# Masked key copies of the later head groups moved from ScalarE to GpSimd, in a two-layer AdaLN transformer kernel

## The chip, the cores and the metric

The kernel runs on 8 cores of one Trainium2 chip, one batch element of x (512 x 128) per core, with no exchange between the cores. The metric is the device time of the slowest core, in microseconds (us). The engines are called TensorE (PE in the rows; PEld is its weight load), VectorE (DVE), ScalarE (ACT), GpSimd (POOL) and SyncE (SP, which only starts transfers here).

## The reference, cut to what matters

```python
h = layernorm(x) * (1 + ca) + sa
x = x + ga * causal_attention_with_alibi(h)      # 16 heads of 8 channels, 512 positions
h = layernorm(x) * (1 + cb) + sb
x = x + gb * moe(h)                              # 8 experts, 2 chosen
h = layernorm(x) * (1 + ca') + sa'
x = x + ga' * attention(h)                       # 8 heads of 16 channels, 512 positions
h = layernorm(x) * (1 + cb') + sb'
x = x + gb' * fp4_ffn(h)
```

The part at issue is in both attentions: for every head h, scores = Q_h K_h^T, softmax over the keys, times V_h.

## The kernel before, in words

One program runs four stages in turn: causal attention "a", a mixture of experts, full attention "c", and a quantized feed-forward network. The work of an attention is written as one list of tasks, (kind, numbers), that all engines walk through in the same order; each engine does its part of a task and passes over tasks in which it has none. So the order of the list is the order of every engine's queue. The lists are made by `Attention.tasks` (L85) with a small planner of credits (1.2 given for each score tile, a T costs 1.0), and `adaln_two_layers` (L1422) puts further tasks between by hand.

Heads are worked on in groups, called tiles in the code: 4 tiles of 4 heads in "a" (`per` = 4), 4 tiles of 2 heads in "c". In the 128 rows of a tile each head has a block of its own. For a tile s:

- K (L504): TensorE makes the keys of the whole tile in one PSUM bank. Q: the same for queries.
- KE (s, i) (L618): for head i, ScalarE reads the bank with a per-partition factor `hot` that is 1 in the head's block and 0 elsewhere (in "c" also with a bias `k_rows`), and writes a 128 x 512 masked copy to `head_keys`, a ring of 12 copies. The last copy of a tile releases the bank; the others count up `keys_ready`. Those for tiles 1 to 3 are spread over the score tiles of the tile before (`keys_made`, L142, and the list `between`).
- S (s, n, i) (L518): TensorE multiplies all queries of the tile by the masked keys of one head, for 128 query rows; VectorE takes the row maxima (L704 in "a" with the mask added, L707 in "c"). There are 12 S in a tile of "a" and 8 in one of "c".
- MP (L709): VectorE splits the maxima in two parts (L717, L719) once all S of the tile are read; M: TensorE turns them round (L531), VectorE adds them to the queries (L723).
- T (h, u) (L535): TensorE makes the transposed scores of head h, ScalarE takes their exponential (L642) into `pt`. In "a" GpSimd sets what lies above the diagonal to zero (L778, counted in `masked`); this is one task for T(4g+3, u) of each group g.
- PV (g, kb) (L548): TensorE multiplies four heads' exponentials by V (L564), after waiting on `masked` in "a".
- OT: the sums are turned back and divided.

TensorE's queue takes the tasks strictly in order, so a PV that waits for a mask holds up the S and T behind it. GpSimd's queue in "a" also holds pieces of the expert weights: LOW (L1688, four of them after S(1,0,0), behind a wait for the maxima of tile 0), HIGHP (L1661), W3H (L1672) and W3L (L1678). Around the change it reads, in the order of the list:

```
tile 0 ... [KE 1,0] [KE 1,1] [KE 1,2] [KE 1,3]
tile 1 ... LOW 0, 1, 2, 3, T 3,0, [KE 2,0] [KE 2,1] [KE 2,2], T 3,1, [KE 2,3]
tile 2 ... T 3,2 (two masks), HIGHP 4, LOW 4, HIGHP 5, LOW 5, T 7,0, HIGHP 6, LOW 6, W3H 0,
           [KE 3,0] [KE 3,1] [KE 3,2] [KE 3,3], T 7,1
tile 3 ... T 7,2 (two masks), HIGHP 7, LOW 7, W3H 1, ...
```

A bracket is where a KE of the list stands; GpSimd does nothing there before the change. In the second layer's attention its queue is empty.

`Clock.keep` (L254) puts multiplications by zero on TensorE, with no use but to keep it busy (L258); their numbers stand in the table `self.keep`. A wait is an instruction of its own, `engine.wait_ge(semaphore, value)`; many of them repeat one that the engine has already passed, as in S, which waits for queries and keys in each of its 12 or 8 steps, and in MP, which waits for every S of the tile.

Of the kernel before, what the change touches and what calls it, by code (L numbers as in the profile page):

```python
# [7 lines left out]
F32R = mybir.dt.float32r  # L8
# [26 lines left out]
class Attention:  # L35
# [8 lines left out]
    def __init__(self, name, heads, causal):  # L44
        self.name, self.heads, self.causal = name, heads, causal
        self.dk = D // heads
        self.rows = 2 + 3 * self.dk + (2 if causal else 0)
        self.block = 28 if causal else 64
        self.per = 4 if causal else 2
        assert self.rows <= self.block  # L50
        self.used = self.per * self.block
        self.tiles = heads // self.per
        self.groups = heads // 4
        self.scale = 1.0 / math.sqrt(self.dk)

# [342 lines left out]
class AttentionPhase:  # L398


    def __init__(self, nc, sb, sem, att, shared, w):
# [8 lines left out]
        self.sem = {n: sem(f"{name}_{n}") for n in (  # L410
            "masked", "keys_ready", "hn_ready", "high_ready", "max_chain", "max_ready", "t_ready", "p_ready",
            "pv_ready", "ot_ready", "rec_ready")}
# [31 lines left out]
    def tensor(self, pe, kind, *k):  # L444
# [3 lines left out]
        dk = att.dk  # L448
        if kind == "MP" and not att.causal and k[0] == att.tiles - 1:
            slot = self.slot("M", *k)  # L450
            slot.wait_free(pe)
            sh["clock"].keep(pe, slot.bank, 3 * BANK)
        if kind in self.KINDS:
            slot = self.slot(kind, *k)
            bank = slot.bank
            if kind == "HT":
                sh["clock"].keep(pe, pv, att.keep["HT1" if k[0] else "HT"])
                pe.wait_ge(sem["hn_ready"], k[0] + 1)
                wait_all(pe, w["ident_ready"])
            if kind in ("QB", "KB"):  # L460
                if kind == "KB" and k[0] == 0:
                    sh["clock"].keep(pe, pv, att.keep["KB"])
                self.slot("HT", *k).wait_read(pe)
                wait_all(pe, w["qk_ready"])
            if kind in ("Q", "K"):

                if k[0] == 0:
                    sh["clock"].keep(pe, pv, att.keep[kind])
# [5 lines left out]
            if kind == "S":  # L474
                first = att.causal and k == (0, 0, 0)
                sh["clock"].keep(pe, pv, 4 * BANK if first else att.keep["S"][k[0]])
            if kind == "M":
                if k[0] in (0, att.tiles - 1) and att.keep["M" if k[0] else "M0"]:
                    slot.wait_free(pe)
                    sh["clock"].keep(pe, bank, att.keep["M" if k[0] else "M0"])  # L480
                pe.wait_ge(sem["max_ready"], k[0] + 1)
            if kind == "OT":
                if not att.causal and k[0] == att.groups - 1:
                    slot.wait_free(pe)
                    sh["clock"].keep(pe, bank, att.keep["OT"])
                pe.wait_ge(sem["ot_ready"], att.copies * (sum(k) + 1))
# [105 lines left out]
    def scalar(self, act, kind, *k):  # L592
# [19 lines left out]
        if kind == "Q" and k[0]:  # L612

            slot = self.slot(kind, *k)
            slot.wait_ready(act)
            nc.scalar.activation(sh["qs"][:, k[0], :], slot.bank, ACT.Identity, bias=w["q_rows"][:, k[0]:k[0] + 1])\
                .then_inc(slot.read, 1)
        if kind == "KE":  # L618

            s, i = k  # L620
            slot, h = self.slot("K", s), s * att.per + i
            if h >= HEAD_KEYS:
                act.wait_ge(sem["t_ready"], self.transposed(h - HEAD_KEYS, len(att.units) - 1) + 1)
            if i == 0:
# [41 lines left out]
    def vector(self, dve, kind, *k):  # L666
# [571 lines left out]
class Fp4Phase:  # L1238
# [27 lines left out]
    def tensor(self, pe, kind, k, n=0):  # L1266
# [5 lines left out]
        if kind == "XT":  # L1272
            if k:
                self.shared["clock"].keep(pe, self.shared["pv"], 20 * BANK)
            self.quantize_x.wait_done(pe, k)
# [12 lines left out]
        if kind == "TR":  # L1288
            if k == self.HB:
                self.shared["clock"].keep(pe, self.shared["pv"], 4 * BANK)  # L1290
            self.quantize_hid[k % self.HB].wait_done(pe, k // self.HB)
# [129 lines left out]

def adaln_two_layers(nc, i, out):  # L1422
    L0, L1 = Attention("a", 16, True), Attention("c", 8, False)
    turned = [("HT", 0), ("HT", 1)]
# [14 lines left out]
    for (head, unit), tasks in split.items():  # L1439
# [19 lines left out]
    for step in norm[1][4:]:  # L1459
# [3 lines left out]
    c_tasks += [*one[:4], ("GV", 3), ("TR", 0), one[4], ("TR", 1), *two[:3], one[5], *two[3:5], *one[6:], ("DN", 0),  # L1463
                ("X", 0), ("TR", 2), ("DF", 1), *two[5:], ("TR", 3), ("DN", 1), ("X", 1)]
    FP4_KINDS = ("F1", "XT", "GU", "GV", "FQ", "TR", "DF", "DN", "X")

    with ExitStack() as ctx:
# [3 lines left out]
        def sem(n):  # L1471
# [19 lines left out]
            "parts": sb("parts", [P, 2, 2, S], F32R), "maxparts": sb("maxparts", [P, 2, TB, P], F32R),  # L1491
            "qs": sb("qs", [P, 4, S], F32R),
            "ot": sb("ot", [P, S]), "rec": sb("rec", [P, 16]), "attn": sb("attn", [P, TB, D]),
# [155 lines left out]
        @block.gpsimd  # L1649
        def _(pool):  # L1650
            def zeros(n, phase):
                dk = phase.att.dk
# [45 lines left out]
            for kind, *k in a_tasks:  # L1698
# [9 lines left out]
                elif kind == "W3L":  # L1708
                    low_down(pool, *k)
                elif kind == "T":  # L1710
                    A.gpsimd(pool, kind, *k)
# [33 lines left out]
            for kind, *k in c_tasks:  # L1745
                if kind in FP4_KINDS:
                    fp4.gpsimd(pool, kind, *k)

        @block.vector
        def _(dve):  # L1750
            blocks = range(TB)

# [116 lines left out]
        @block.tensor  # L1869
        def _(pe):  # L1870
            for kind, *k in a_tasks:
                if kind in ("MC", "MOD"):
                    slot = Slot(slots, "a", kind, *k)
                    if kind == "MC":
                        clock.keep(pe, sh["pv"], L0.keep["MC"])
                    slot.wait_free(pe)
# [120 lines left out]
```

## Time and profile before

| | |
|---|---|
| median of 3 runs | 220.96 us (220.73 to 220.98) |
| the profiled execution's own time | 219.86 us |
| its span, slowest core (core 3) | 218.1 us |
| spans of all cores | 215.7 to 218.1 us |
| mean granted TensorE clock | 0.997 on cores 0 to 2, 0.982 to 0.984 on cores 3 to 7 |
| share of the span busy: TensorE, VectorE, ScalarE, GpSimd | 90%, 71%, 53%, 39% |
| of TensorE's busy time, the multiplications by zero (L258) | 36.6 of 197.3 us |
| first layer's attention | about 7 to 74 us |
| second layer's attention | about 142 to 192 us |

The profile is of one execution, seen on the slowest core: from the first to the last instruction there are 218.1 us, and the execution's own time has 1.8 us around that. "Busy" counts only computing instructions, not waits. A row of the timeline gives the start and the duration in us, the engine, the line of the kernel, the operation, what is written and read, and how many of its kind follow one another; in brackets stands how long the engine was idle before it and what ended that.

### The profile page before, as it was taken

The page shows a single profiled execution, that of the slowest core. Times are in us where ns is not written, and L with a number is a line of the kernel's source. Part 1 is how long each engine was busy: PE and PEld are TensorE (multiplying, and loading weights), DVE is VectorE, ACT ScalarE, POOL GpSimd, SP SyncE. Part 2 cuts the span into 40 slices and gives each one's busy share as a digit, 9 for nine tenths or more (in the row PEclk, how much of TensorE's full clock was granted, in tenths as well). Part 3 has the DMA queues.
Part 4 walks back from the last instruction along what each step waited for, and adds up shares of the span by engine and source line. Part 5 has one row for each costly group of instructions (what it writes and reads, how often), then busy time and mean ns, then how long its engine had stood idle before and what let it go on. Part 6 is the DMA issues. An engine that isn't in the chain of part 4 may idle for free.

```text
span 218.1 us, 3267 instructions; the slowest of 8 cores (215.7 to 218.1 us)
## 1 busy us (share of the span) xinstructions
PE 197.3 (90%) x982; PEld 118.6 (54%) x982; DVE 155.9 (71%) x456; ACT 115.5 (53%) x225; POOL 85.2 (39%) x100
## 2 busy tenths in 40 slices
PE   7999789989988889999999998977989999998773
PEld 2545466456645437776677684444546445263453
DVE  0558877658776576899699854955988666459892
ACT  2664987585765534545535354056098575451340
POOL 8100483976567344778799942310000001001000
PEclk9999999999999999999999999999999998899799
DMA  4699920000000054056990000000000000000001
GB/s 112 136 240 315 301 66 0 3 0 0 2 5 0 3 106 138 3 100 109 239 225 5 0 0 3 0 2 0 2 0 3 0 0 0 3 0 0 0 7 46
DMA packets 9087, 11.85 MB, mean 54 GB/s; under 512 B 2839, under 2 KB 5847, under 8 KB 9070
## 3 DMA queue, kind: packets, MB, share of 16 engines
q1 hardware_dynamic: 8350, 10.85, 20.2%
q10 hardware_dynamic: 720, 0.79, 1.4%
q8 instruction: 9, 0.15, 0.3%
q14 instruction: 8, 0.07, 0.1%
HBM read 11.35 MB, written 0.28 MB: 53 GB/s over the span
## 4 chain that ended last, share of the span: by engine, by line
PE 63%; DVE 16%; ACT 12%; issue 4%; DMA 2%; POOL 1%; ACTq 0%; DVEq 0%
PE banks L904 11%; PE banks L545 9%; PE banks L564 8%; PE banks L527 6%; PE banks L943 4%; PE banks L509 4%; ACT a_pt L642 3%; PE banks L258 3%; DMA X<-in_x 2%; ACT a_head_keys L629 2%; PE banks L580 2%; PE banks L1305 2%; ACT c_pt L642 1%; PE banks L531 1%; PE banks L1887 1%
## 5 line engine op out<-in xcount | busy, mean ns | idle before, releaser
L258 PE MATMUL banks<-zeros_bf 128*128 128x512 bf16 x138 | 36.6, 399 | 1.4 <-POOL zeros_bf L1691 1.4
L704 DVE CUSTOM_DVE_ANT_0 last_weights<-banks,mask 128x256 bf16<-128x256 f32 (+2 forms) x64 | 28.3, 488 | 9.8 <-PE banks L527 9.3
L642 ACT ACTIVATE a_pt<-banks 128x384 f32<-128x384 f32 (+1 forms) x48 | 23.5, 533 | 4.8 <-PE banks L545 4.3
L707 DVE TENSOR_REDUCE c_negmax<-banks 128x1 f32<-128x512 f32 x32 | 20.6, 684 | 5.3 <-PE banks L527 5.3
L258 PEld LDWEIGHTS banks<-zeros_bf 128*128 128x128 bf16 x138 | 13.6, 102 | 17.5 <-issue 5.6
L306 POOL TENSOR_TENSOR f_rstd<-f_mv,power 128x2 f32<-128x2 f32 x2 | 1.5, 727 | 53.3 <-DVE f_mv L292 53.3
L642 ACT ACTIVATE c_pt<-banks 128x512 f32<-128x512 f32 x32 | 17.7, 600 | 7.7 <-PE banks L545 7.2
L545 PE MATMUL banks<-qs,a_head_keys 128*128 128x256 f32 (+2 forms) x64 | 18.3, 349 | 2.8 <-ACT a_pt L642 1.7
L1688 POOL TENSOR_TENSOR w_low<-w_raw,w_high 128x704 fp32r<-128x704 f32 x8 | 13.4, 1698 | 17.3 <-DVE maxparts L719 17.0
L527 PE MATMUL banks<-a_head_keys,qs 128*128 128x256 f32 (+2 forms) x64 | 19.8, 363 | 0.2 <-issue 0.2
L904 PE MATMUL banks<-moe_y_high,w_high 128*128 128x512 f32 x44 | 18.5, 421 | 0.2
L904 PE MATMUL banks<-moe_y_low,w_high 128*128 128x512 f32 x44 | 17.4, 396 | 0.0
L904 PE MATMUL banks<-moe_y_high,w_low 128*128 128x512 f32 x44 | 17.3, 394 | 0.0
L1168 POOL TENSOR_TENSOR qs<-moe_u,parts 128x512 fp32r<-128x512 f32 x11 | 15.2, 1382 | 3.3 <-ACT parts L1004 3.2
L1104 DVE TENSOR_TENSOR moe_u<-moe_u,banks 128x512 f32<-128x512 f32 x22 | 14.8, 672 | 1.9 <-PE banks L904 1.8
L545 PEld LDWEIGHTS banks<-qs,a_head_keys 128*128 128x128 f32 x64 | 10.5, 188 | 9.1 <-ACT a_pt L642 7.3
L545 PE MATMUL banks<-qs,c_head_keys 128*128 128x512 f32 x32 | 13.9, 474 | 1.7 <-ACT c_pt L642 1.6
L527 PE MATMUL banks<-c_head_keys,qs 128*128 128x512 f32 x32 | 13.9, 454 | 0.4 <-issue 0.3
L778 POOL TENSOR_SCALAR_AFFINE_SELECT a_pt<-a_pt 128x512 f32<-128x512 f32 x14 | 8.8, 637 | 13.4 <-ACT a_pt L642 13.4
L1164 POOL TENSOR_TENSOR moe_u<-moe_u,moe_rows 128x512 f32<-128x512 f32 x9 | 12.4, 1386 | 3.5 <-DMA moe_rows<-moe_share_dram 3.5
L527 PEld LDWEIGHTS banks<-a_head_keys,qs 128*128 128x128 f32 x64 | 10.9, 189 | 4.3 <-issue 3.4
L997 ACT ACTIVATE banks<-banks 128x512 f32<-128x512 f32 x13 | 7.6, 582 | 10.2 <-PE banks L904 10.2
(247 smaller groups left out, 410.0 us busy)
## 6 DMA issues: line engine op xcount, KB each, us to landing
moe_rows<-moe_share_dram SPq DMA_DIRECT2D x8, 256.0 KB, 9.3
w_raw<-in_W1T SPq DMA_DIRECT2D x2, 704.0 KB, 11.5
w_raw<-in_W2T SPq DMA_DIRECT2D x2, 704.0 KB, 14.9
moe_rows<-moe_share_dram SPq DMA_DIRECT2D x4, 192.0 KB, 8.2
w_raw<-in_W3P SPq DMA_DIRECT2D x1, 704.0 KB, 16.1
w_single<-in_W3S SPq DMA_DIRECT2D x1, 704.0 KB, 17.1
wv_wide<-in_Wv SPq DMA_DIRECT2D x1, 512.0 KB, 5.0
moe_rows<-moe_share_dram SPq DMA_DIRECT2D x4, 128.0 KB, 10.1
```

Source lines behind the costliest of these rows:

```text
L258: self.nc.tensor.matmul(bank[:, 0:n], self.zeros[:, 0:P], self.zeros[:, 0:n], start=True, stop=True)
L527: last = nc.tensor.matmul(bank[:, c:c + att.keys(q)], qs[:, s, q * P:(q + 1) * P], self.head_keys(h)[:, 0:att.keys(q)], start=True, stop=True)
L545: last = nc.tensor.matmul(bank[:, c:c + S - first], self.head_keys(h)[:, kb * P:(kb + 1) * P], qs[:, s, first:S], start=True, stop=True)
L564: last = nc.tensor.matmul(pv[rows:rows + SPARE, first:S], self.vaug[:, kb, 4 * g + h, :], pt[:, g % 2, h, c:c + S - first], start=kb == 0, ...
L642: nc.scalar.activation(sh["pt"][:, g % 2, h % 4, start:start + width], self.transposed_bank(n)[0][:, 0:width], ACT.Exp)\
L704: last = nc.vector.tensor_tensor_reduce(sums, bank[:, c:c + keys], sh["mask"][:, S - keys:S], 1.0, LOWEST, ALU.add, ALU.max, top)
L707: last = nc.vector.tensor_reduce(top, bank[:, c:c + keys], AX.X, ALU.max)
L904: last = nc.tensor.matmul(out[:, c % 3, :], weight[:, k, c * P:(c + 1) * P], y[:, :], start=p == 0, stop=p == 2)
L1104: nc.vector.tensor_tensor(self.u_tile(c), self.u_tile(c), self.gate[:, c % 3, :], ALU.mult)\
L1164: self.nc.gpsimd.tensor_tensor(self.u_tile(c), self.u_tile(c), self.row_tile(self.row[c]), ALU.mult)\
L1168: self.nc.gpsimd.tensor_tensor(self.low_tile(c), self.u_tile(c), self.high_tile(c).bitcast(F32), ALU.subtract)\
L1688: nc.gpsimd.tensor_tensor(m["low"][:, :, cols], m["raw"][:, :, cols], m["high"][:, :, cols].bitcast(F32), ALU.subtract).then_inc(ready["lo ...
```

## The change

It takes the KE tasks of tiles 1 to 3 out of both lists (those of tile 0 stay) and puts two kinds in their places. KC (s): ScalarE copies the bank once, without factor, to a new 128 x 512 buffer `keys` in SBUF, and this releases the bank. KP (s, i): GpSimd multiplies `keys` by the head's `hot` (in "c" it also adds `k_rows`) into `head_keys` and counts up the new semaphore `later_keys`, on which S waits for tiles 1 to 3. KC stands where KE (s, 0) stood and KP (s, i) where KE (s, i) stood. There is one buffer, so KC of tiles 2 and 3 waits for the KPs of the tile before. The wait for the ring of 12 copies moves from KE to KP.

The multiplications by zero become tasks WARM of the list, in the same places and numbers as before. A wrapper `Once` around every engine drops a wait whose value that engine has already waited for, and MP waits for the last S of its tile alone.

```diff
+class Once:
+    def __init__(self, engine):
+        self.engine, self.seen = engine, {}
+
+    def wait_ge(self, semaphore, value):
+        if self.seen.get(semaphore.name, 0) < value:
+            self.seen[semaphore.name] = value
+            self.engine.wait_ge(semaphore, value)
...
@@ tensor
-            if i == att.per - 1:
+            if s:
+                pe.wait_ge(sem["later_keys"], (s - 1) * att.per + i + 1)
+            elif i == att.per - 1:
                 self.slot("K", s).wait_read(pe)
             else:
-                pe.wait_ge(sem["keys_ready"], s * (att.per - 1) + i + 1)
+                pe.wait_ge(sem["keys_ready"], i + 1)
...
@@ scalar
+        if kind == "KC":
+
+            s = k[0]
+            slot = self.slot("K", s)
+            slot.wait_ready(act)
+            if s > 1:
+                act.wait_ge(sem["later_keys"], (s - 1) * att.per)
+            nc.scalar.activation(sh["keys"][:, :], slot.bank, ACT.Copy).then_inc(slot.read, 1)
         if kind == "KE":
 
             s, i = k
             slot, h = self.slot("K", s), s * att.per + i
-            if h >= HEAD_KEYS:
-                act.wait_ge(sem["t_ready"], self.transposed(h - HEAD_KEYS, len(att.units) - 1) + 1)
...
@@ vector, MP
-            for tile in att.score_tiles:
-                self.slot("S", s, *tile).wait_read(dve)
+            self.slot("S", s, *att.score_tiles[-1]).wait_read(dve)
...
@@ gpsimd
+        if kind == "KP":
+
+            att, (s, i) = self.att, k
+            h, w, keys = s * att.per + i, self.w, self.shared["keys"]
+            if i == 0:
+                self.slot("K", s).wait_read(pool)
+                wait_all(pool, w["hot_ready"])
+            if h >= HEAD_KEYS:
+                pool.wait_ge(self.sem["t_ready"], self.transposed(h - HEAD_KEYS, len(att.units) - 1) + 1)
+            hot = w["hot"][:, i:i + 1]
+            if att.causal:
+                last = self.nc.gpsimd.tensor_scalar(self.head_keys(h), keys[:, :], hot, None, ALU.mult)
+            else:
+                last = self.nc.gpsimd.tensor_scalar(self.head_keys(h), keys[:, :], hot, w["k_rows"][:, i:i + 1], ALU.mult,
+                                                    ALU.add)
+            last.then_inc(self.sem["later_keys"], 1)
...
+def later_keys(tasks, warm):
+    out = []
+    for task in tasks:
+        out += [("WARM", n, *((("PV",) if to is None else to))) for at, n, to in warm if at == task]
+        if task[0] == "KE" and task[1]:
+            out += [("KC", task[1])] * (task[2] == 0) + [("KP", *task[1:])]
+        else:
+            out.append(task)
+    return out
```

## Rows read from the trace of the kernel before

**Rows 1.** The page: busy time of the engines; then windows: PE, PEld, DVE, ACT, POOL busy.

```profile
PE 197.3 (90%) x982; PEld 118.6 (54%) x982; DVE 155.9 (71%) x456; ACT 115.5 (53%) x225; POOL 85.2 (39%) x100
...
24.70:36.90 12.20, 11.40 (x70) 7.45 (x68) 8.96 (x40) 10.61 (x21) 7.88 (x6) 1.00 0.29 88
36.90:50.00 13.10, 11.91 (x77) 7.26 (x71) 8.51 (x38) 8.61 (x18) 10.06 (x11) 1.00 0.00 1
...
158.00:167.00 9.00, 7.99 (x31) 4.92 (x30) 7.83 (x14) 7.56 (x14) 0.00 (x0) 1.00 0.01 2
```

**Rows 2.** The chain that ended last, in time: start us, us, what.

```profile
30.87 0.69 ACT a_head_keys L629
```

**Rows 3.** ScalarE groups by shape: a masked copy, a plain copy, the second layer's.

```profile
L629 ACT ACTIVATE a_head_keys<-banks,a_hot 128x512 fp32r<-128x512 f32 x16 | 10.6, 697 | 2.8 <-PE banks L512 2.3 <-issue 0.4
...
L631 ACT ACTIVATE c_head_keys<-banks,c_hot 128x512 fp32r<-128x512 f32 x8 | 6.1, 783 | 1.9 <-PE banks L509 1.9
...
L654 ACT ACTIVATE ot<-banks 128x512 f32<-128x512 f32 x3 | 1.8, 600 | 4.3 <-PE banks L564 4.3
```

**Rows 4.** GpSimd timeline, 24 to 52 us: start us, us; idle before in brackets.

```profile
24.69 6.66 POOL L1688 TENSOR_TENSOR w_low<-w_raw,w_high 128x704 fp32r<-128x704 f32 x4 [16.99 <-DVE maxparts L719]
31.28 0.66 POOL L778 TENSOR_SCALAR_AFFINE_SELECT a_pt<-a_pt 128x512 f32<-128x512 f32 x1
34.30 0.63 POOL L778 TENSOR_SCALAR_AFFINE_SELECT a_pt<-a_pt 128x512 f32<-128x512 f32 x1 [2.36 <-ACT a_pt L642]
37.05 1.22 POOL L778 TENSOR_SCALAR_AFFINE_SELECT a_pt<-a_pt 128x512 f32<-128x512 f32 x2 [2.11 <-ACT a_pt L642]
38.22 0.77 POOL L1661 CAST w_high<-w_raw 128x704 fp32r<-128x704 f32 x1
...
44.16 0.64 POOL L778 TENSOR_SCALAR_AFFINE_SELECT a_pt<-a_pt 128x512 f32<-128x512 f32 x1 [0.91 <-ACT a_pt L642]
...
47.23 0.41 POOL L1672 CAST w_high<-w_raw 128x256 fp32r<-128x256 f32 x1
48.53 0.63 POOL L778 TENSOR_SCALAR_AFFINE_SELECT a_pt<-a_pt 128x512 f32<-128x512 f32 x1 [0.90 <-ACT a_pt L642]
50.72 1.22 POOL L778 TENSOR_SCALAR_AFFINE_SELECT a_pt<-a_pt 128x512 f32<-128x512 f32 x2 [1.55 <-ACT a_pt L642]
```

**Rows 5.** ScalarE timeline: the first masked copy for tile 1.

```profile
20.48 0.69 ACT L629 ACTIVATE a_head_keys<-banks,a_hot 128x512 fp32r<-128x512 f32 x1 [0.66 <-PE banks L512]
```

**Rows 6.** GpSimd groups: copies, additions and the two plain tensor_scalar instructions.

```profile
L1168 POOL TENSOR_TENSOR qs<-moe_u,parts 128x512 fp32r<-128x512 f32 x11 | 15.2, 1382 | 3.3 <-ACT parts L1004 3.2
...
L1661 POOL CAST w_high<-w_raw 128x704 fp32r<-128x704 f32 x4 | 3.1, 774 | 0.0
...
L1602 POOL TENSOR_SCALAR c_wqk<-c_wqk 128x128 f32<-128x128 f32 x1 | 0.6, 556 | 0.0
...
L1604 POOL TENSOR_SCALAR c_bqk<-c_bqk 128x1 f32<-128x1 f32 x1 | 0.2, 229 | 0.0
```

**Rows 7.** Timeline: one VectorE line beside a GpSimd memset, and later alone.

```profile
90.58 1.81 POOL L1722 MEMSET c_places<- 128x2048 f32 x1
...
90.64 1.78 DVE L383 TENSOR_SCALAR w_unit<-w_unit 128x24 f32<-128x24 f32 x1
...
185.94 0.17 DVE L383 TENSOR_SCALAR fx_unit<-fx_unit 128x16 f32<-128x16 f32 x1
```

**Rows 8.** TensorE timeline: the last products of heads 4 to 7.

```profile
52.48 0.42 PE L564 MATMUL banks<-a_pt,a_vaug 128*32 128x128 f32 x8
```

**Rows 9.** The second layer, timeline: TensorE in flow; one of the small VectorE steps.

```profile
159.84 0.43 PE L545 MATMUL banks<-qs,c_head_keys 128*128 128x512 f32 x1
160.11 0.39 PE L527 MATMUL banks<-c_head_keys,qs 128*128 128x512 f32 x1
160.34 0.42 PE L545 MATMUL banks<-qs,c_head_keys 128*128 128x512 f32 x1
...
163.00 0.17 DVE L717 CAST maxparts<-c_negmax 128x8 fp32r<-128x8 f32 x1
```

More of the change, by code:

```diff
@@ L219, in wait, with dma_start @@
         engine.wait_ge(semaphore, value)
+class Once:
[5 more added lines that the diff above has]
+            self.engine.wait_ge(semaphore, value)
+    def dma_start(self, dst, src):
+        return self.engine.dma_start(dst, src)
 def wait_all(engine, waits):
@@ L410, in __init__ @@
         self.sem = {n: sem(f"{name}_{n}") for n in (
-            "masked", "keys_ready", "hn_ready", "high_ready", "max_chain", "max_ready", "t_ready", "p_ready",
+            "masked", "keys_ready", "later_keys", "hn_ready", "high_ready", "max_chain", "max_ready", "t_ready", "p_ready",
             "pv_ready", "ot_ready", "rec_ready")}
@@ L448, in tensor @@
         dk = att.dk
[L449 to L452, printed above, removed]
+        if kind == "WARM":
+            n, *task = k
+            if task == ["PV"]:
+                bank = pv
+            elif task[0] == "T":
+                bank, before = self.transposed_bank(self.transposed(*task[1:]))
+                wait(pe, sem["p_ready"], before)
+            else:
+                slot = self.slot(*task)
+                slot.wait_free(pe)
+                bank = slot.bank
+            sh["clock"].keep(pe, bank, n * BANK)
         if kind in self.KINDS:
@@ L456, in tensor @@
             if kind == "HT":
-                sh["clock"].keep(pe, pv, att.keep["HT1" if k[0] else "HT"])
                 pe.wait_ge(sem["hn_ready"], k[0] + 1)
@@ L460, in tensor @@
             if kind in ("QB", "KB"):
-                if kind == "KB" and k[0] == 0:
-                    sh["clock"].keep(pe, pv, att.keep["KB"])
                 self.slot("HT", *k).wait_read(pe)
@@ L473, in tensor @@
                 wait_all(pe, w["v_ready"])
-            if kind == "S":
-                first = att.causal and k == (0, 0, 0)
-                sh["clock"].keep(pe, pv, 4 * BANK if first else att.keep["S"][k[0]])
             if kind == "M":
-                if k[0] in (0, att.tiles - 1) and att.keep["M" if k[0] else "M0"]:
-                    slot.wait_free(pe)
-                    sh["clock"].keep(pe, bank, att.keep["M" if k[0] else "M0"])
                 pe.wait_ge(sem["max_ready"], k[0] + 1)
             if kind == "OT":
-                if not att.causal and k[0] == att.groups - 1:
-                    slot.wait_free(pe)
-                    sh["clock"].keep(pe, bank, att.keep["OT"])
                 pe.wait_ge(sem["ot_ready"], att.copies * (sum(k) + 1))
@@ L1272, in tensor @@
         if kind == "XT":
-            if k:
-                self.shared["clock"].keep(pe, self.shared["pv"], 20 * BANK)
             self.quantize_x.wait_done(pe, k)
@@ L1419, in sync, with first_tasks @@
         sp.wait_ge(self.sem["stored"], 16 * (TB // self.HB))
-def adaln_two_layers(nc, i, out):
-    L0, L1 = Attention("a", 16, True), Attention("c", 8, False)
+def later_keys(tasks, warm):
[4 more added lines that the diff above has]
+            out += [("KC", task[1])] * (task[2] == 0) + [("KP", *task[1:])]
+        else:
+            out.append(task)
+    return out
+def first_tasks(L0):
     turned = [("HT", 0), ("HT", 1)]
@@ L1444, in adaln_two_layers, with second_tasks @@
     a_tasks += [("W3L", 2), ("W3L", 3), ("P1", 0), ("P1", 1), ("P2", 0), ("P2", 1)]
+    return later_keys(a_tasks, [
+        (("MC", 0), 14, None), (("HT", 0), 4, None), (("HT", 1), 2, None), (("KB", 0), 2, None), (("K", 0), 2, None),
+        (("Q", 0), 1, None), (("S", 0, 0, 0), 4, None), (("M", 0), 3, ("M", 0)),
+        (("M", L0.tiles - 1), 3, ("M", L0.tiles - 1))])
+def second_tasks(L1):
+    turned = [("HT", 0), ("HT", 1)]
+    halves = [(kind, half) for kind in ("KB", "QB") for half in range(len(HALVES))]
+    first = lambda att: [("K", 0), ("KE", 0, 0), ("Q", 0)] + [("KE", 0, i) for i in range(1, att.per)]
     c_tasks = L1.tasks(turned + halves + first(L1) + [("K", 1)],
@@ L1464, in adaln_two_layers @@
                 ("X", 0), ("TR", 2), ("DF", 1), *two[5:], ("TR", 3), ("DN", 1), ("X", 1)]
+    return later_keys(c_tasks, [
+        (("HT", 0), 31, None), (("HT", 1), 2, None), (("K", 0), 2, None),
+        *[(("S", 0, *tile), 1, None) for tile in L1.score_tiles], (("M", 0), 3, ("M", 0)),
+        (("MP", L1.tiles - 1), 3, ("M", L1.tiles - 1)), (("OT", L1.groups - 1), 2, ("OT", L1.groups - 1)),
+        (("XT", 1), 20, None), (("TR", Fp4Phase.HB), 4, None)])
+def adaln_two_layers(nc, i, out):
+    L0, L1 = Attention("a", 16, True), Attention("c", 8, False)
+    a_tasks, c_tasks = first_tasks(L0), second_tasks(L1)
     FP4_KINDS = ("F1", "XT", "GU", "GV", "FQ", "TR", "DF", "DN", "X")
@@ L1491, in adaln_two_layers @@
             "parts": sb("parts", [P, 2, 2, S], F32R), "maxparts": sb("maxparts", [P, 2, TB, P], F32R),
-            "qs": sb("qs", [P, 4, S], F32R),
+            "qs": sb("qs", [P, 4, S], F32R), "keys": sb("keys", [P, S]),
             "ot": sb("ot", [P, S]), "rec": sb("rec", [P, 16]), "attn": sb("attn", [P, TB, D]),
@@ L1610, in _ @@
         def _(sp):
+            sp = Once(sp)
             sp.dma_start(X[:, :, :], i["x"].rearrange("(t p) d -> p t d", p=P)).then_inc(loaded["x"], 16)
@@ L1650, in _ @@
         def _(pool):
+            pool = Once(pool)
             def zeros(n, phase):
@@ L1709, in _ @@
                     low_down(pool, *k)
-                elif kind == "T":
+                else:
                     A.gpsimd(pool, kind, *k)
@@ L1745, in _ @@
             for kind, *k in c_tasks:
-                if kind in FP4_KINDS:
-                    fp4.gpsimd(pool, kind, *k)
+                (fp4 if kind in FP4_KINDS else C).gpsimd(pool, kind, *k)
         @block.vector
         def _(dve):
+            dve = Once(dve)
             blocks = range(TB)
@@ L1831, in _ @@
         def _(act):
+            act = Once(act)
             def high(act, e):
@@ L1870, in _ @@
         def _(pe):
+            pe = Once(pe)
             for kind, *k in a_tasks:
```

9 lines of the change are left out of this document (removed).

## The prediction

> **What bounds the kernel now.** I read the page first. TensorE is busy for 90% of the span and GpSimd for 39% [rows 1], but part of TensorE's share is multiplication by zero, so the average doesn't say what a microsecond of ScalarE is worth. The windows of tiles 1 and 2 of the first attention do: TensorE is idle for 12.20 - 11.40 = 0.8 us in the one and 13.10 - 11.91 = 1.2 us in the other, ScalarE works for 10.61 and 8.61 us of them, and GpSimd for 7.88 and 10.06 us [rows 1]. The chain that ended last passes through masked key copies four times in these two tiles, as at 30.87 us [rows 2]: there ScalarE sets the pace, with exponentials and copies in one queue. In the second layer TensorE is idle for 1.0 us of 158 to 167 us [rows 1]. Last I read GpSimd's own timeline, as the work goes there. From 24.69 us, when its wait for the first maxima ends, to 51.94 us, when the masks of head 7 end (50.72 + 1.22), it is idle for only 2.36 + 2.11 + 0.91 + 0.90 + 1.55 = 7.8 us [rows 4]. Its masks are needed by TensorE: the products of head group 1 end at 52.90 us, a microsecond after the last of them [rows 4, 8].
>
> **What ScalarE gets back.** In the first layer 12 masked copies of 0.70 us become 3 plain ones of 0.60 [rows 3], in the second 6 of 0.78 become 3: in all 13.1 us of ScalarE become 3.6. It is worth what its successor leaves. In tiles 1 and 2 TensorE can close at most its idle 0.8 and 1.2 us. In the second layer I take 0.6 us of the 1.0 us there, since VectorE is busy for 7.83 of those 9.00 us. The bank is released earlier too, which in tile 0 can give a few tenths; I count none, as GpSimd holds what follows.
>
> **What GpSimd is given.** 12 KPs in the first layer, 6 in the second. No such instruction is in the trace. **From below**, a converting copy of 704 columns takes 0.77 us [rows 6]; in proportion to its columns 512 are 0.56, and as a short instruction still costs some 0.2 us (the one column of L1604 took 0.23), 0.64 is fairer, as for the masks of 512 columns at 0.63 [rows 4]. **From above**, the operation itself, tensor_scalar, took 0.556 us for 128 columns and 0.229 for one [rows 6]; the line through both is 2.57 ns a column, so 1.54 us for 512. An addition of two tensors with 512 columns is between, at 1.38. I take d = 1.4 us: the same operation is the nearer row, and I don't expect one input to be dearer than two. The ends 0.6 and 1.54 stay for the range.
>
> The Trainium skill (GPSIMD Engine Reference, section 3.1) has a loop with up to two operations per element bound by its port at 1.03 cycles per element, and two-input addition at some 2.5. By that rule alone 512 columns would be an estimated 0.44 us plus the start of the instruction. The trace's copies and additions agree with it, its tensor_scalar of 128 columns doesn't.
>
> **The walk along GpSimd's queue**, at d = 1.4. The bank of tile 1 is copied from 20.48 us on [rows 5], so its first KP starts at about 21.1 and four end at 26.7. The four LOWs start there rather than at 24.69 [rows 4]. From the LOWs' start to the end of the masks of head 3 the busy work is 6.6 + 0.64 + 0.63 + 1.22 = 9.1 us [rows 4], and four KPs now stand among it: 26.7 + 9.1 + 5.6 = 41.4 us instead of 38.27. TensorE's product waits for these masks, with the score tiles of tile 2 behind it, so that tile is 3.1 us late. The next mask is then asked for at 44.16 + 3.1 = 47.3 us (HIGHP 4 to LOW 5 lasted from 38.22 to 44.16 - 0.91, so 5.0 us, and are done at 46.4). It takes 0.64, HIGHP 6 to W3H 0 take 2.84 (44.80 to 47.64), four KPs 5.6, three masks 1.85: 58.2 us instead of 51.94, so **6.3 us later** [rows 4]. Behind that, in tile 3, no KPs stand; the delay stays, as TensorE's queue is in order. The same sum at other d: 0.64 us gives -0.9 (the masks can be asked for no earlier than TensorE's idle time lets them), 0.85 gives -0.1, 1.1 gives +2.7, 1.2 gives +3.9, 1.54 gives +8.0.
>
> Read without a walk: eight KPs go into 7.8 us of idle time, so above some 0.9 us each they lengthen the path.
>
> **The second layer.** GpSimd is empty there. K of tile 2 is ready at about 160.1; KC and two KPs end at some 163.5 us at d = 1.4, and the first S of tile 2 that needs the second copy started at 164.09: no wait. But VectorE's MP starts at 163.00 [rows 9], beside a KP. The trace shows what that can cost [rows 7]: one VectorE tensor_scalar of 24 columns lasted 1.78 us beside a GpSimd memset of 1.81 us and ended with it, a like one of 16 columns elsewhere took 0.17. I take 0.4 us of the 0.6 back, so -0.2 here; between -0.6 and +0.4 (two tiles).
>
> The Trainium skill (SBUF — State Buffer, "Who interferes with whom") says that the port pair of the two engines is an exclusive lock for a whole instruction, taken by VectorE when it has two SBUF inputs or runs a two-port mode. The trace agrees [rows 7]. By it MP waits for a whole KP; without it the second layer keeps its -0.6. It speaks against the change, and in the first layer the queue's delay covers it.
>
> **Repeated waits.** S drops two of its three waits, in 80 S. In flow, an S starts 0.27 us after the T ahead of it, and a T, with its single wait, 0.23 us after the S [rows 9]. So an S's two further waits are worth at most some 0.04 us, 3.2 us in all if TensorE set the pace everywhere; nothing at least, as a sequencer can run ahead while its engine works. I take 0.4, for the few tiles where it is on the path. MP's dropped waits are passed while the last S is read: nothing. WARM moves nothing, its numbers and places are equal: nothing.
>
> **The sum.** +6.3 - 0.2 - 0.4 = +5.7 us. The profiled execution's own time is 219.86 us, which makes 225.6; the median of the runs is 1.10 us above that execution, so **226.7 us**. Its own range, with d from 1.2 to 1.54: 219.86 + 1.10 + 3.9 - 1.0 = 223.9, to +8.0 with no gain elsewhere, 229.0.
>
> **The rivals.** (1) **The KP costs what a copy does**, d of 0.6 to 0.8. Then GpSimd's idle time holds them, the first layer gives -0.9, the second -0.6, the waits -0.4: 219.1 us, or 217.7 if TensorE closes all its idle time and the waits give more; at most 220.0. It decides below d = 0.85. For it: copy and mask rows at 0.6 to 0.8 [rows 4, 6], and that no two-input work is in a KP; against it: the only rows of the operation itself. This is also where the skill's rule on the port would end, as named above. (2) **The KP costs about 1 us** (0.85 to 1.1): first layer -0.1 to +2.7, the rest -1.0: 219.9 to 222.7; both signs are in it. (3) **The later_keys wait** stops an S itself: at d = 1.4 KP (1,3) ends at 26.7, when S(1,0,3) started at about 27.1, so it takes d of 1.5 or more; it is inside the upper end of the forecast. That the change doesn't do what it says (the KPs of tile 1 not ahead of the LOWs) the order of the list excludes.
>
> **How the numbers follow.** Chances: forecast 0.55, rival 1 0.32, rival 2 0.13 (0.04 faster, 0.03 same, 0.06 slower). So faster by over 0.2% (about what a measurement here can tell) 0.36, within it 0.03, slower 0.61. The range leaves out about 1 in 10 at each end: of rival 1 what lies below 218.4, and of the forecast what lies above 228.6. The likeliest case alone has 223.9 to 229.0.
>
> **What would show it.** L1688's first group starting at some 26.7 us rather than 24.69; GpSimd without idle time from 21 to 47 us; KPs of 1.4 us each, 18 of them; the products L564 waiting for GpSimd's masks in tiles 1 to 3; VectorE's L717 or L719 longer than 0.2 us. A KP of under 0.85 us in the profile makes the forecast wrong, and then the chain should hold fewer ScalarE pieces. If KPs are dear and the time still isn't longer, then the masks weren't what TensorE's queue turned on.

## The result and the profile after

The changed kernel takes 230.97 us (median of 5 runs, 229.62 to 231.56) against 220.96 us before: a ratio of 1.0467, with a 95% interval of 1.0448 to 1.0487. It is 10 us slower. The profiled execution took 229.62 us with a span of 227.9 us (core 6), so 9.8 us more than the span before. It is the shortest of the five, with the cores of one die over 1% longer than those of the other at a lower clock; in the other four the slowest core has a span of 229.2 to 229.8 us.

The page first: busy time, the granted TensorE clock in 40 slices of the span, and the engines' shares of the chain that ended last.

```profile
PE 200.8 (88%) x972; PEld 120.4 (53%) x982; DVE 156.8 (69%) x456; ACT 107.2 (47%) x213; POOL 107.9 (47%) x118
...
PEclk9999999799599999999999999999999996799799
...
PE 57%; DVE 14%; POOL 14%; ACT 9%; issue 3%; DMA 2%; ACTq 0%; DVEq 0%; POOLq 0%
```

GpSimd works 107.9 us instead of 85.2 [rows 1], and it stands in the chain with 14%. TensorE does the same work, but two slices of the first attention show its clock at 7 and 5 tenths. GpSimd's own groups say what a KP costs, in the first layer (L785) and in the second (L787); the columns are those of rows 6.

```profile
L785 POOL TENSOR_SCALAR a_head_keys<-keys,a_hot 128x512 fp32r<-128x512 f32 x12 | 18.7, 1579 | 13.4 <-ACT keys L633 13.4
...
L787 POOL TENSOR_SCALAR c_head_keys<-keys,c_hot 128x512 fp32r<-128x512 f32 x6 | 4.6, 767 | 21.5 <-ACT keys L633 21.5
```

The same count of columns costs 1.58 us in one layer and 0.77 in the other. The lines differ in one thing that matters, as the experiments show: L785 multiplies and has no second operation, L787 multiplies and adds.

GpSimd's timeline of the first attention, to be laid beside rows 4 (the last line is the first work behind this attention, which stood at 75.13 us before):

```profile
20.81 6.21 POOL L785 TENSOR_SCALAR a_head_keys<-keys,a_hot 128x512 fp32r<-128x512 f32 x4 [13.41 <-ACT keys L633]
26.98 6.67 POOL L1746 TENSOR_TENSOR w_low<-w_raw,w_high 128x704 fp32r<-128x704 f32 x4
33.57 0.67 POOL L807 TENSOR_SCALAR_AFFINE_SELECT a_pt<-a_pt 128x512 f32<-128x512 f32 x1
34.20 4.67 POOL L785 TENSOR_SCALAR a_head_keys<-keys,a_hot 128x512 fp32r<-128x512 f32 x3
38.80 0.66 POOL L807 TENSOR_SCALAR_AFFINE_SELECT a_pt<-a_pt 128x512 f32<-128x512 f32 x1
39.42 1.59 POOL L785 TENSOR_SCALAR a_head_keys<-keys,a_hot 128x512 fp32r<-128x512 f32 x1
40.94 1.25 POOL L807 TENSOR_SCALAR_AFFINE_SELECT a_pt<-a_pt 128x512 f32<-128x512 f32 x2
...
48.85 0.64 POOL L807 TENSOR_SCALAR_AFFINE_SELECT a_pt<-a_pt 128x512 f32<-128x512 f32 x1 [1.68 <-ACT a_pt L656]
...
52.30 6.20 POOL L785 TENSOR_SCALAR a_head_keys<-keys,a_hot 128x512 fp32r<-128x512 f32 x4
58.44 1.83 POOL L807 TENSOR_SCALAR_AFFINE_SELECT a_pt<-a_pt 128x512 f32<-128x512 f32 x3
...
85.22 0.42 POOL L1772 MEMSET wg_raw<- 128x384 f32 x1 [3.30 <-DVE X L766]
```

From 20.81 to 47.2 us the queue has no gap. The LOWs start at 26.98 instead of 24.69, the masks of head 3 end at 42.2 instead of 38.27, those of head 7 at 60.27 instead of 51.94. TensorE's waits on GpSimd in this attention, none of which stood among its longest before (us in all, times, the longest):

```profile
PE banks L572 <- POOL a_pt L807: 6.4, 3, 2.7
PE banks L535 <- POOL a_head_keys L785: 2.3, 3, 0.9
```

The products (L572, L564 before) wait 6.4 us for masks, the score tiles (L535, L527 before) 2.3 us for keys. Then what the forecast had no term for. The windows, columns as in rows 1 with the granted clock behind the five engines:

```profile
40.00:44.00 4.00, 3.96 (x30) 2.04 (x22) 1.39 (x4) 0.39 (x1) 3.92 (x5) 0.59 0.00 0
...
56.00:60.00 4.00, 1.28 (x13) 0.69 (x15) 1.30 (x3) 0.00 (x0) 4.00 (x5) 0.62 0.01 4
57.00:58.00 1.00, 0.00 (x0) 0.00 (x0) 0.37 (x1) 0.00 (x0) 1.00 (x1) 0.50 0.00 0
60.00:64.00 4.00, 4.00 (x27) 1.71 (x17) 1.12 (x3) 0.63 (x2) 3.11 (x4) 0.53 0.00 0
64.00:68.00 4.00, 3.81 (x25) 2.92 (x27) 3.73 (x19) 3.75 (x8) 1.08 (x2) 1.00 0.00 0
```

TensorE is granted half its clock, 1.2 GHz instead of 2.4, for part of each stretch: 0.59 on average in 40 to 44 us and 0.53 in 60 to 64. The first fall comes at about 39.9 us, just behind a wait, and lasts to about 43.1; the second comes inside a wait, by 57 us, and lasts to about 63.4. Its busy time behind them is full because the same products last longer; its timeline has the two products behind the longest waits:

```profile
39.52 1.22 PE L572 MATMUL banks<-a_pt,a_vaug 128*32 128x384 f32 x8 [2.19 <-POOL a_pt L807]
...
59.15 2.36 PE L572 MATMUL banks<-a_pt,a_vaug 128*32 128x384 f32 x16 [2.72 <-POOL a_pt L807]
```

The first eight products last 1.22 us. The mask for head group 1 was 8.3 us late (60.27 against 51.94), the end of the attention is 10.1 us late (85.22 against 75.13).

These are two cores, and the cores don't start in step. GpSimd's first instruction of the attention, `a_rstd`, starts at 6.69 us on core 3 before and at 6.38 on core 6 now:

```profile
6.69 1.01 POOL L306 TENSOR_TENSOR a_rstd<-a_mv,power 128x4 f32<-128x4 f32 x1 [1.44 <-DVE a_mv L292]
6.38 1.01 POOL L317 TENSOR_TENSOR a_rstd<-a_mv,power 128x4 f32<-128x4 f32 x1 [1.15 <-DVE a_mv L303]
```

Counted from there, the attention lasts 78.8 us instead of 68.4, so 10.4 us more. Below, the experiments are compared in this way too.

The second layer gains instead. Between GpSimd's last `rstd` ahead of it and the first behind it lay 184.01 - 141.82 = 42.2 us before; now it is 41.4 on core 6, whose clock is lowered for a part of it, and 41.0 or 41.1 on the other seven:

```profile
151.90 0.72 POOL L317 TENSOR_TENSOR c_rstd<-c_mv,power 128x2 f32<-128x2 f32 x1 [1.44 <-DVE c_mv L303]
...
193.29 0.72 POOL L317 TENSOR_TENSOR f_rstd<-f_mv,power 128x2 f32<-128x2 f32 x1 [14.61 <-DVE f_mv L303]
```

### The profile page after: what moved, and what is told of

Read it like the earlier page. It is cut to its first block, busy times and chain, and to the rows that moved or that the text cites. A ratio compares the mean times of both kernels' runs of the same rounds, so it can differ in the third digit from the quotient of the medians.

```text
span 227.9 us, 3000 instructions; the slowest of 8 cores (223.6 to 227.9 us)
## 1 busy us (share of the span) xinstructions
PE 200.8 (88%) x972; PEld 120.4 (53%) x982; DVE 156.8 (69%) x456; ACT 107.2 (47%) x213; POOL 107.9 (47%) x118
## 4 chain that ended last, share of the span: by engine, by line
PE 57%; DVE 14%; POOL 14%; ACT 9%; issue 3%; DMA 2%; ACTq 0%; DVEq 0%; POOLq 0%
PE banks L933 14%; PE banks L572 8%; POOL a_head_keys L785 7%; PE banks L553 6%; PE banks L972 4%; PE banks L535 4%; POOL w_low L1746 4%; ACT a_pt L656 3%; PE banks L515 2%; PE banks L269 2%; DVE c_negmax L721 2%; PE banks L588 2%; DMA X<-in_x 2%; PE banks L1330 2%; PE banks L580 1%
## 5 line engine op out<-in xcount | busy, mean ns | idle before, releaser
L269 PE MATMUL banks<-zeros_bf 128*128 128x512 bf16 x130 | 34.7, 400 | 1.8 <-POOL zeros_bf L1749 1.4
L656 ACT ACTIVATE a_pt<-banks 128x384 f32<-128x384 f32 (+1 forms) x48 | 23.0, 529 | 10.1 <-PE banks L553 9.4
L785 POOL TENSOR_SCALAR a_head_keys<-keys,a_hot 128x512 fp32r<-128x512 f32 x12 | 18.7, 1579 | 13.4 <-ACT keys L633 13.4
L535 PE MATMUL banks<-a_head_keys,qs 128*128 128x256 f32 (+2 forms) x64 | 20.9, 379 | 2.6 <-POOL a_head_keys L785 2.3
L269 PEld LDWEIGHTS banks<-zeros_bf 128*128 128x128 bf16 x138 | 13.6, 102 | 17.2 <-issue 5.2
L572 PE MATMUL banks<-a_pt,a_vaug 128*32 128x512 f32 (+3 forms) x128 | 13.1, 520 | 6.4 <-POOL a_pt L807 6.4
L535 PEld LDWEIGHTS banks<-a_head_keys,qs 128*128 128x128 f32 x64 | 11.5, 194 | 8.7 <-issue 7.2
L787 POOL TENSOR_SCALAR c_head_keys<-keys,c_hot 128x512 fp32r<-128x512 f32 x6 | 4.6, 767 | 21.5 <-ACT keys L633 21.5
L535 PE MATMUL banks<-c_head_keys,qs 128*128 128x512 f32 x32 | 14.0, 457 | 0.3 <-DVE c_negmax L721 0.2
## 6 DMA issues: line engine op xcount, KB each, us to landing
w_raw<-in_W1T SPq DMA_DIRECT2D x2, 704.0 KB, 10.4
```

The costliest lines, as they stand in the source:

```text
L269: self.nc.tensor.matmul(bank[:, 0:n], self.zeros[:, 0:P], self.zeros[:, 0:n], start=True, stop=True)
L535: last = nc.tensor.matmul(bank[:, c:c + att.keys(q)], qs[:, s, q * P:(q + 1) * P], self.head_keys(h)[:, 0:att.keys(q)], start=True, stop=True)
L572: last = nc.tensor.matmul(pv[rows:rows + SPARE, first:S], self.vaug[:, kb, 4 * g + h, :], pt[:, g % 2, h, c:c + S - first], start=kb == 0, ...
L656: nc.scalar.activation(sh["pt"][:, g % 2, h % 4, start:start + width], self.transposed_bank(n)[0][:, 0:width], ACT.Exp)\
L785: last = self.nc.gpsimd.tensor_scalar(self.head_keys(h), keys[:, :], hot, None, ALU.mult)
```

## The experiments

The theory after the result: a KP that only multiplies takes 1.58 us of GpSimd, the queue holds the masks back, and TensorE's waits then cost clock as well. The rivals: the detour through GpSimd costs whatever its price (hand-over, VectorE locked out), or the dropped waits do. Every ratio is to the kernel before, run beside the experiment on the same chip.

### e1: the first layer's KP in two operations

```diff
-                last = self.nc.gpsimd.tensor_scalar(self.head_keys(h), keys[:, :], hot, None, ALU.mult)
+                last = self.nc.gpsimd.tensor_scalar(self.head_keys(h), keys[:, :], hot, 0.0, ALU.mult, ALU.add)
```

> The changed kernel, with the first layer's KP written as multiply and add of 0.0 instead of a multiply alone; the second layer's KP, multiply and add, took 0.77 us there against 1.58 us. Theory (the length of a KP in GpSimd's queue is the cause): KPs of about 0.77 us, the masks of head 7 end at some 51.5 us instead of 60.3, no half clock in tiles 1 and 2, and the time is 219 to 220.5 us, so 0.2 to 0.9% below the kernel before. Rival (the detour by GpSimd itself costs: the hand-over from ScalarE, and VectorE's small steps locked out): a good part of the 10 us stays, 224 us or more.

Measured: 218.14 us, a ratio of 0.9855 to the kernel before (0.9828 to 0.9882). One argument more in one line, and the change is worth 1.45% instead of costing 4.67%. GpSimd's timeline:

```profile
21.03 2.69 POOL L785 TENSOR_SCALAR a_head_keys<-keys,a_hot 128x512 fp32r<-128x512 f32 x4 [13.50 <-ACT keys L633]
24.34 6.67 POOL L1746 TENSOR_TENSOR w_low<-w_raw,w_high 128x704 fp32r<-128x704 f32 x4 [0.62 <-DVE maxparts L732]
...
45.82 2.71 POOL L785 TENSOR_SCALAR a_head_keys<-keys,a_hot 128x512 fp32r<-128x512 f32 x4
48.47 1.82 POOL L807 TENSOR_SCALAR_AFFINE_SELECT a_pt<-a_pt 128x512 f32<-128x512 f32 x3
...
73.18 0.42 POOL L1772 MEMSET wg_raw<- 128x384 f32 x1 [3.30 <-DVE X L766]
```

Four KPs take 2.69 us instead of 6.21, so they are done before the wait of the LOWs ends, and four before the masks of head 7 fit into what was idle time: the masks end at 50.3 us, 1.6 ahead of the kernel before. Among TensorE's longest waits no GpSimd line stands any more but the one at the start, and the windows from 20 to 64 us are all granted 1.00. It came out 1 us below the expected 219 to 220.5; a KP was 0.69 us, not 0.77, and the waits were worth more (e2); that these two make up the whole difference isn't shown. The rival falls: the detour itself costs nothing that shows.

### e2: the dropped waits alone

```diff
--- the kernel before
+++ e2
+            pool = Once(pool)
...
-            for tile in att.score_tiles:
-                self.slot("S", s, *tile).wait_read(dve)
+            self.slot("S", s, *att.score_tiles[-1]).wait_read(dve)
```

The class `Once` is that of the change; sp, dve, act and pe are wrapped likewise.

> The kernel before with the repeated waits dropped on all engines and MP waiting for the last S alone; keys as before. Theory: 0 to 0.4 us faster, 220.5 to 221. Rival (the waits are worth 0.04 us per S): up to 3 us faster, 218 to 219. Second rival (dropped waits disturb the order of the engines): slower.

Measured: 219.87 us, ratio 0.9951 (0.9928 to 0.9974), so 0.6 to 1.6 us faster. That is more than the 0.4 us taken and below the 3 us that its bound allowed; neither theory's number holds, the sign does, so the dropped waits are no cause of the loss. The traces show about 0.7 us of it: counted from `a_rstd`, the first attention lasts 68.0 or 68.1 us on five of the eight cores, where it was 68.4 or 68.5 on six of eight before, and the second takes 42.07 us on the slowest core and 41.9 to 42.0 on the others instead of 42.2:

```profile
141.20 0.72 POOL L321 TENSOR_TENSOR c_rstd<-c_mv,power 128x2 f32<-128x2 f32 x1 [1.44 <-DVE c_mv L307]
183.27 0.73 POOL L321 TENSOR_TENSOR f_rstd<-f_mv,power 128x2 f32<-128x2 f32 x1 [41.34 <-DVE f_mv L307]
```

Which of the dropped waits give this wasn't taken apart, and where the rest of the 1.1 us lies isn't shown.

### e3: keys by GpSimd in the second layer only

```diff
-        if task[0] == "KE" and task[1]:
+        if moved and task[0] == "KE" and task[1]:
```

`moved` is False for the first layer's list. S and KE of the first layer wait as they did before; the rest is the changed kernel.

> The changed kernel with the first layer's keys made by ScalarE as before; KC and KP only in the second layer, where a KP took 0.77 us. Theory: the second layer gains about 0.8 us as in the changed kernel's trace (f_rstd 9.3 us late where the stage began 10.1 us late), so 219.8 to 220.3 us with the waits. Rival (that 0.8 us came from the stage's late start or its clock): no difference from the run with the waits alone.

Measured: 219.30 us, ratio 0.9921 (0.9893 to 0.9949). The second attention takes 183.57 - 142.51 = 41.06 us, against 42.07 in e2:

```profile
142.51 0.72 POOL L317 TENSOR_TENSOR c_rstd<-c_mv,power 128x2 f32<-128x2 f32 x1 [1.45 <-DVE c_mv L303]
...
183.57 0.73 POOL L317 TENSOR_TENSOR f_rstd<-f_mv,power 128x2 f32<-128x2 f32 x1 [14.25 <-DVE f_mv L303]
```

So by the trace about 1.0 us come from there, or 0.9 by the seven other cores (41.0 to 41.1 against 41.9 to 42.0). Of the whole times only the medians differ, by 0.6 us; the two intervals overlap. The time was somewhat below what was expected.

### e4: ten forms of the instruction by themselves

They stand in the kernel before, ahead of the second layer's tasks, where GpSimd is idle; each waits for the one ahead. In the order of the lines:

```python
tensor_scalar(probe, keys, hot, None, ALU.mult)             # L1753, 512 columns
tensor_scalar(probe, keys, hot, row, ALU.mult, ALU.add)     # L1754
tensor_scalar(probe, keys, hot, 0.0, ALU.mult, ALU.add)     # L1755
tensor_scalar(probe, keys, 1.0, None, ALU.mult)             # L1756
tensor_scalar(probe, keys, 1.0, 0.0, ALU.mult, ALU.add)     # L1757
# L1758, L1759: as the first two, 256 columns; L1760, L1761: 128 columns
tensor_copy(probe, keys)                                    # L1762
```

> The kernel before with ten GpSimd instructions, each waited for, put ahead of the second layer's tasks, where GpSimd is idle. Theory (the slow form is a single operation without a second one): multiply alone 1.5 to 1.6 us at 512 columns, with a pointer or a constant, some 0.9 at 256 and 0.55 at 128; multiply and add 0.77 at 512, in proportion 0.45 at 256 and 0.3 at 128; the copy 0.6. Rival (pointer operands or the first layer's crowd of instructions make it slow): multiply alone is 0.77 or less here too.

```profile
143.09 1.58 POOL L1753 TENSOR_SCALAR c_head_keys<-c_head_keys,c_hot 128x512 fp32r<-128x512 f32 x1
144.78 0.76 POOL L1754 TENSOR_SCALAR c_head_keys<-c_head_keys,c_hot 128x512 fp32r<-128x512 f32 x1
145.63 0.69 POOL L1755 TENSOR_SCALAR c_head_keys<-c_head_keys,c_hot 128x512 fp32r<-128x512 f32 x1
146.41 1.49 POOL L1756 TENSOR_SCALAR c_head_keys<-c_head_keys 128x512 fp32r<-128x512 f32 x1
147.99 0.62 POOL L1757 TENSOR_SCALAR c_head_keys<-c_head_keys 128x512 fp32r<-128x512 f32 x1
...
150.38 0.60 POOL L1760 TENSOR_SCALAR c_head_keys<-c_head_keys,c_hot 128x128 fp32r<-128x128 f32 x1
151.09 0.44 POOL L1761 TENSOR_SCALAR c_head_keys<-c_head_keys,c_hot 128x128 fp32r<-128x128 f32 x1
151.60 0.61 POOL L1762 CAST c_head_keys<-c_head_keys 128x512 fp32r<-128x512 f32 x1
```

The multiplication alone is the slow one, with a pointer (1.58 us) and with a constant (1.49), in an idle GpSimd. With an addition behind it, it takes 0.62 to 0.76 us, near the copy's 0.61. From 128 to 512 columns the single operation costs (1.58 - 0.60) / 384 = 2.55 ns a column, the double one (0.76 - 0.44) / 384 = 0.83 ns. At 256 columns they take 0.92 and 0.55 us. The short ones are dearer than expected (0.60 against 0.55 and 0.44 against 0.3 at 128 columns), as each has a fixed part (about 0.3 us, by the line through 128 and 512 columns) that the expectation left out. The rival (pointers, or the crowd of the first layer) falls.

### e5: the fast form, made twice

```diff
+                self.nc.gpsimd.tensor_scalar(self.shared["twice"][:, :], keys[:, :], hot, 0.0, ALU.mult, ALU.add).then_inc(self.sem["twice"], 1)
+                pool.wait_ge(self.sem["twice"], (s - 1) * att.per + i + 1)
+                last = self.nc.gpsimd.tensor_scalar(self.head_keys(h), keys[:, :], hot, 0.0, ALU.mult, ALU.add)
```

> The first layer's KP in its fast form (multiply and add of 0.0, 0.69 us), but each made twice, the first time into a buffer that nobody reads: 1.4 to 1.5 us of GpSimd a head, with none of the slow instruction. Theory (what counts is GpSimd's time per head, whatever the instruction): as the changed kernel or up to 3 us below it, 228 to 231 us, with half clock in tiles 1 and 2 again. Rival (the slow instruction does harm beyond its length, by a lock of the port for 1.6 us at a stretch): about 219 to 222 us.

Measured: 231.12 us, ratio 1.0464 (1.0439 to 1.0489), as the changed kernel's 1.0467, with no slow instruction left in the first layer (24 of 0.69 us), and a little above the 228 to 231 us expected. So what counts is GpSimd's time per head, not a harm of the slow instruction. TensorE runs at half clock here too, in three of these windows throughout:

```profile
40.00:44.00 4.00, 4.00 (x30) 2.07 (x22) 1.39 (x3) 0.08 (x1) 3.82 (x6) 0.50 0.00 0
44.00:48.00 4.00, 4.00 (x10) 2.27 (x11) 1.41 (x5) 1.11 (x2) 2.90 (x3) 0.50 0.00 0
...
60.00:64.00 4.00, 3.20 (x21) 1.07 (x25) 0.07 (x1) 0.00 (x0) 3.91 (x6) 0.50 0.00 0
```

With 1.45 us a head, 0.13 less than in the changed kernel, the queue alone should give about 1.5 us back. Counted from `a_rstd`, the masks of head 7 do end at 51.9 us on core 7, against 53.0 on most cores of the changed kernel. On core 3, the slowest, they end at 55.0, behind ten microseconds at half clock: there the clock took more than that.

### e6: TensorE kept busy while it waits

```diff
-        (("M", L0.tiles - 1), 3, ("M", L0.tiles - 1))])
+        (("M", L0.tiles - 1), 3, ("M", L0.tiles - 1)),
+        (("PV", 0, 1), 9, ("S", 2, 0, 1)), (("PV", 1, 1), 11, ("S", 3, 0, 2))])
```

> The changed kernel, KPs slow as they are, with 9 multiplications by zero ahead of PV (0, 1) and 11 ahead of PV (1, 1), into score banks that are free there: they fill TensorE's two longest waits for GpSimd's masks and move nothing else. Theory (some 2 us and more of the 10 are TensorE at half clock behind these waits): granted clock of 1.00 in both stretches, 227.5 to 229 us. Rival (GpSimd's queue alone sets the end, the clock is hidden behind it): 230.5 to 231.5 us as before the edit.

Measured: 227.55 us, ratio 1.0305 (1.0287 to 1.0323), 1.6% of the kernel before below the changed kernel, some 3.5 us. TensorE's timeline on core 7, the slowest, has the multiplications by zero (L269) and the product behind the first of them; the last line is of core 0:

```profile
37.51 2.12 PE L269 MATMUL banks<-zeros_bf 128*128 128x512 bf16 x9
...
39.87 0.85 PE L572 MATMUL banks<-a_pt,a_vaug 128*32 128x384 f32 x8 [0.24 <-POOL a_pt L807]
...
56.34 3.50 PE L269 MATMUL banks<-zeros_bf 128*128 128x512 bf16 x11
55.69 2.55 PE L269 MATMUL banks<-zeros_bf 128*128 128x512 bf16 x11
```

The windows of core 7:

```profile
40.00:44.00 4.00, 3.24 (x32) 1.50 (x29) 1.82 (x4) 0.60 (x1) 3.91 (x5) 1.00 0.00 0
...
56.00:60.00 4.00, 4.00 (x18) 1.76 (x21) 1.22 (x3) 0.00 (x0) 4.00 (x6) 0.72 0.00 0
60.00:64.00 4.00, 4.00 (x37) 2.52 (x30) 2.36 (x9) 1.89 (x4) 2.58 (x3) 1.00 0.00 0
```

In tile 1 the clock stays at 1.00 on all eight cores, and the eight products after the wait take 0.85 us where they took 1.22 on core 6 of the changed kernel. In tile 2 it stays at 1.00 on cores 0 to 4 and 6. On cores 5 and 7, the slowest, it falls at about 55 us, ahead of the multiplications by zero: these then take 3.50 us for 11 instead of 2.55 and keep the products behind them waiting. It is back at 1.00 from about 58 us on. So the expectation of 1.00 in both stretches missed on two cores; that of the time held.

The cores side by side show what the clock costs in this attention. All times are in us; the first column of them is counted from the start of `a_rstd`, and the end is the start of GpSimd's first work behind the attention (`wg_raw`).

| kernel, cores | to the end of head 7's masks | from there to the end | both |
|---|---|---|---|
| before, all | 45.2 to 45.7 | 23.2 | 68.4 to 68.9 |
| e2, all | 45.1 to 45.8 | 22.8 to 22.9 | 68.0 to 68.6 |
| e1, all | 43.7 to 44.1 | 22.9 to 23.0 | 66.7 to 67.0 |
| e6, cores 0 to 4 and 6 (clock 1.00) | 53.0 to 53.5 | 22.9 | 75.9 to 76.4 |
| e6, cores 5 and 7 | 53.5 and 53.0 | 24.1 | 77.6 and 77.1 |
| changed, cores 0 to 3 and 7 | 53.0 | 24.5 to 24.8 | 77.5 to 77.8 |
| changed, core 6 | 53.89 | 24.95 | 78.84 |
| changed, cores 4 and 5 | 55.6 and 56.1 | 24.4 | 80.0 and 80.6 |

At full clock GpSimd's queue costs about 7.5 us here (75.9 against 68.4). Half clock adds 1.5 to 2.1 us behind the masks on every core of the changed kernel, and ahead of them nothing, 0.9, or 2.6 to 3.1 us. What is left of the whole time in e6, 6.6 us, is this queue less the gains elsewhere, and some clock on cores 5 and 7.

## Why the prediction was wrong

It forecast 226.7 us, at most 228.6; measured are 230.97. The direction, the first cause and its place were right: GpSimd's queue between 21 and 52 us, the masks, TensorE's queue in order behind them. Two things failed, the price of a KP and "the delay stays". Its steps one by one:

- **The price of a KP, the term that was mis-sized.** The text had 1.54 us from the only rows of the operation itself, L1602 and L1604 [rows 6], and took 1.4: "I don't expect one input to be dearer than two". It is dearer: 1.58 us against 1.38 for an addition of 512 columns (L1168). The line through the two rows, at 2.57 ns a column, was right to 3%. Both rows are multiplications alone, with a constant (`tensor_scalar(..., att.scale, None, ALU.mult)` in the kernel), so they priced the first layer's form. And one price was taken for all 18 KPs, though the diff shows two forms; the second layer's costs 0.77.
- **The walk along the queue** holds. With 1.58 us in place of 1.4 its own sum gives the end of head 7's masks at 60.4 us, so 8.4 us late instead of 6.3. Measured are 60.27 on core 6, and that this is so near is luck: the core starts 0.3 us ahead of core 3 before, and half clock holds its masks back by 0.9. Counted from `a_rstd`, the masks are 7.8 us late at full clock (53.0 against 45.2), so the sum is some 0.7 us too long; 0.4 of that is that KPs follow one another every 1.55 us, not 1.58.
- **"The delay stays"** was the step that failed. It would stay at full clock, where 22.9 us lie behind the masks, as in e2. In the changed kernel TensorE falls to half its clock, on every core somewhere from 55 to 62 us and on seven of eight also at about 35 to 41 us, and the delay grows by 1.5 to 2.1 us behind the masks (24.4 to 24.95 us against 22.9). The forecast read the clock nowhere in these tiles, as rows 1 show it at 1.00, and asked only what a wait displaces, not what it does to the work behind it. e6 measures it: 3.5 us of the whole time, on cores 5 and 7 still with some 1.2 us of it left. The two errors together take the result out of the range; with 1.54 us it had 229.0 at its upper end, without the clock.
- **The second layer.** The 0.4 us for VectorE's MP didn't come: KPs of 0.77 us end ahead of MP there, L732 takes 0.176 us as before, and the layer gained 0.8 us on core 6 of the changed kernel and 1.2 on the others, of which the keys give 0.9 (e3) and the waits the rest, where -0.2 was put. In the first layer the MP steps did get longer beside the KPs:

```profile
L732 DVE TENSOR_TENSOR maxparts<-a_negmax,maxparts 128x16 fp32r<-128x16 f32 x4 | 1.7, 414 | 0.1
L730 DVE CAST maxparts<-a_negmax 128x16 fp32r<-128x16 f32 x4 | 1.5, 366 | 0.1
...
L732 DVE TENSOR_TENSOR maxparts<-c_negmax,maxparts 128x8 fp32r<-128x8 f32 x4 | 0.7, 176 | 0.1
```

Before they took 192 and 184 ns. They stand in no wait of TensorE's list, as the queue was later still. The Trainium skill's exclusive lock (SBUF — State Buffer, "Who interferes with whom") agrees with these rows, and decided nothing.

- **The repeated waits** are worth 1.1 us (0.6 to 1.6), not 0.4; the bound of 3.2 us held.
- **Rival 3**, S itself waiting for keys, did come true in part, as a KP is over the 1.5 us that it needed: three waits of 0.7, 0.9 and 0.7 us. They add nothing to the end of the masks, since GpSimd has no gap in its queue there.
- **Rival 1**, a KP at the price of a copy, is what e1 builds: 218.14 us against the 219.1 worked out for it, within its 217.7 to 220.0. By the rule of the Trainium skill on loops of up to two operations (GPSIMD Engine Reference, section 3.1), both forms would take an estimated 0.86 ns a column, 1.03 cycles at the 1.2 GHz of its example. The traces agree with it for the double form, at 0.83 ns a column, and not for the single, at 2.55.

So the 9.8 us between the two spans are: the first attention +10.1, which is 7.5 for the queue (less what the dropped waits give), 2.9 for half clock and -0.3 for the earlier start; the second -0.8; the end +0.5 (227.9 - 193.29 against 218.1 - 184.01), where the clock of the last slices is also lower. The best kernel here is e1, 1.45% or some 3 us below the kernel before.

## What to carry to other kernels

Work that is moved to a quiet engine has to fit between what that engine already does: eight copies against 7.8 us of idle time, counted along its queue, gave the end to about 0.7 us once the price was right. Price each form of an instruction by its own rows, two short ones if there is nothing else, and don't correct them by what seems natural; and compare the forms in the diff with one another, since one more argument was worth some 13 us here. Where TensorE is made to wait longer, ask what clock the work behind the wait will get.

## What the runs showed of the hardware

- GpSimd's tensor_scalar with one operation takes 1.58 us for 128 x 512 (pointer) or 1.49 (constant), with two operations 0.76, 0.69 or 0.62 (two pointers, a pointer and a constant, two constants), a converting copy 0.61. The second operation makes it faster by a factor of 2.1 to 2.4.
- TensorE's granted clock fell to 0.50 in all eight cores of the changed kernel around its waits for GpSimd's masks, but not at the same point. The first fall came at about 35 us on cores 0, 2, 3 and 7, behind a wait of 1.5 us, and was over by 39; at 39.9 us on core 6, behind a wait of 2.2 us; at about 41 us on cores 4 and 5, where it lasted some 13 us though TensorE was busy for nearly all of them; and not at all on core 1, whose wait of 2.2 us left it at 1.00. The same eight products took 1.22 us on core 6 and 0.85 on core 1.
- A fall that is over before the wait ends costs nothing: the masks of head 7 end 53.0 us behind `a_rstd` on cores 0, 2, 3 and 7 as on core 1. One behind the wait cost 0.9 us on core 6 and 2.6 to 3.1 us on cores 4 and 5.
